# Six small norms of a Fourier layer: inverse root as a power on GpSimd

### What is the reference?

```python
x = x + L0(_gn(x))   # line attention
x = x + L1(_gn(x))   # Fourier operator with attention over time: the layer changed here
x = x + L2(_gn(x))   # triangle product
x = x + L3(_gn(x))   # triangle product
```

```python
def _inorm(x, w=None, b=None):
    mu = jnp.mean(x, axis=(-2, -1), keepdims=True)
    var = jnp.var(x, axis=(-2, -1), keepdims=True)
    y = (x - mu) * jax.lax.rsqrt(var + EPS)      # EPS = 1e-05
    if w is not None:
        y = y * w[None, :, None, None] + b[None, :, None, None]
    return y

xn  = _inorm(xa, norm1_w, norm1_b)               # norm of the layer's input
...
a   = _inorm(p + xa, attn_w, attn_b)
an  = _inorm(a, norm2_w, norm2_b)
m   = _fno_layer(an, m0cw, m0sw, H, W, inner_norm=True, act=True)
m   = _fno_layer(m, m1cw, m1sw, H, W, inner_norm=True, act=False)
out = _inorm(m, mon_w, mon_b) + a
```

### Which lines change?

In `inverse_root`, ScalarE's square root with epsilon as bias and VectorE's reciprocal are replaced by two GpSimd operations: an addition of epsilon, and a power with exponent -1/2. Epsilon and the exponent are columns of one element, broadcast over the 128 columns. The exponent's column is a new constant, loaded with the others at the start.

```diff
     c["eps"] = np.full((P, 1), EPS)
+    c["minus_half"] = np.full((P, 1), -0.5)
...
     with nc.Block() as block:
         before = step.n
 
-        @block.scalar
-        def _(act):
-            act.wait_ge(step.sem, before)
-            step(act, act.activation(temp, var, ACT.Sqrt, bias=m.consts["eps"][:, 0:1]))
-        root = step.n
-
-        @block.vector
-        def _(dve):
-            dve.wait_ge(step.sem, root)
-            step(dve, dve.reciprocal(out, temp))
+        @block.gpsimd
+        def _(pool):
+            pool.wait_ge(step.sem, before)
+            step(pool, pool.tensor_tensor(temp, var, m.consts["eps"][:, 0:1].to_broadcast([P, N]), ALU.add))
+            step(pool, pool.tensor_tensor(out, temp, m.consts["minus_half"][:, 0:1].to_broadcast([P, N]), ALU.pow))
```

### What does the profiler show before the change?

One profiled execution on the slowest core, in us unless ns is written; L12 is line 12 of the kernel. 1 busy time (PEld: TensorE's weight loads), 2 busy tenths in 40 slices (PEclk: granted clock), 3 DMA queues, 4 the chain that ended last, 5 costly groups with the idle time before them and its releaser, 6 DMA issues. The chain is left out here.

```text
span 2402.1 us, 51519 instructions
## 1 busy us (share of the span) xinstructions
PE 1869.0 (78%) x14100; PEld 1415.6 (59%) x14100; DVE 1663.9 (69%) x4126; ACT 1559.9 (65%) x3843; POOL 594.5 (25%) x653
## 2 busy tenths in 40 slices
PE   3999638677777999999879698000978886789998
PEld 2666427677766999998557576000356632357843
DVE  5777787799966888886445477776677387357246
ACT  2777513377778888887757586853866554676566
POOL 1444332155520000000600000032256421136211
PEclk9999969799999999999989899555999998899999
DMA  4000100300000000000000011531312143222057
GB/s 158 1 0 0 47 8 0 126 15 0 0 1 0 2 0 0 0 0 1 0 1 0 18 69 54 140 96 51 127 70 83 35 140 106 107 79 92 9 176 244
DMA packets 65009, 123.37 MB, mean 51 GB/s; under 512 B 10672, under 2 KB 13744, under 8 KB 63280
## 3 DMA queue, kind: packets, MB, share of 16 engines
q1 hardware_dynamic: 60624, 121.51, 14.6%
q10 hardware_dynamic: 4320, 1.09, 0.2%
HBM read 63.85 MB, written 58.72 MB: 51 GB/s over the span
## 5 line engine op out<-in xcount | busy, mean ns | idle before, releaser
L1351 PE MATMUL bank<-l_pt,X 128*128 128x128 f32 x2176 | 265.0, 275 | 0.0
L1285 DVE SCALAR_TENSOR_TENSOR X<-X 128x256 f32<-128x256 f32 x544 | 227.1, 479 | 45.9 <-ACT X L1314 45.7
L1351 PEld LDWEIGHTS bank<-l_pt,X 128*128 128x128 f32 x2176 | 253.7, 192 | 0.0
L1314 ACT ACTIVATE X<-X 128x256 f32 (+1 forms) x544 | 231.9, 500 | 3.3 <-PEq L1166 3.3
L1464 ACT ACTIVATE l_q<-X,l_pt 128x128 f32 (+1 forms) x384 | 157.2, 482 | 32.3 <-POOL l_q L1718 20.9
L1101 PE MATMUL bank<-X,l_q 128*128 128x128 f32 x1280 | 158.1, 280 | 12.5 <-DVE l_q L1022 10.5
L1101 PEld LDWEIGHTS bank<-X,l_q 128*128 128x128 f32 x1280 | 149.6, 194 | 15.3 <-DVE l_q L1022 10.8
L1393 POOL TENSOR_TENSOR Y<-Y,X 128x512 f32 x32 | 40.0, 1269 | 467.2 <-ACT X L1428 467.2
L1022 DVE SCALAR_TENSOR_TENSOR l_q<-X,l_q 128x256 f32<-128x256 f32 x288 | 147.8, 575 | 3.3 <-ACT l_q L1127 3.3
L2096 PE MATMUL bank<-l_ws_parts,l_pj_high 64*128 64x256 f32 x1024 | 127.3, 309 | 27.3 <-POOL l_pj_low L2081 13.2
L1340 PE MATMUL bank<-c_eye,X 128*128 128x128 f32 x1088 | 142.9, 275 | 6.1 <-DVE X L1285 6.1
(11 more groups left out here) (303 smaller groups left out, 5239.6 us busy)
## 6 DMA issues: line engine op xcount, KB each, us to landing
chunks_kept<-l_nz_x SPq DMA_DIRECT2D x64, 256.0 KB, 2.0
gates_kept<-l_pj_g SPq DMA_DIRECT2D x64, 256.0 KB, 2.0
l_ot_x<-chunks_kept SPq DMA_DIRECT2D x64, 256.0 KB, 3.5
l_ot_g<-gates_kept SPq DMA_DIRECT2D x64, 256.0 KB, 3.9
X<-in_x SPq DMA_DIRECT2D x4, 2048.0 KB, 14.3
x_kept<-Y SPq DMA_DIRECT2D x8, 1024.0 KB, 12.0
chunks_kept<-l_q SPq DMA_DIRECT2D x32, 256.0 KB, 2.0
l_q<-chunks_kept SPq DMA_DIRECT2D x32, 256.0 KB, 2.7
```

The costliest lines, as they stand in the source:

```text
L1285: last = dve.scalar_tensor_tensor(out=values[:, g % 2, n, :], in0=t.xs_flat[:, ds(2 * p + 1, 1), :].rearrange("p a n -> p (a n)"), scalar= ...
L1314: ins = act.activation(values[:, g % 2, n, :], t.xs_flat[:, ds(2 * p, 1), :].rearrange("p a n -> p (a n)"), ACT.Identity, scale=t.v[:, ds( ...
L1351: mm = pe.matmul(m.ps[4 + 2 * par + b][:, 0:N], v_sb[:, g % 2, b, n * P:(n + 1) * P], t.pt[:, b, 4 * g + n, :], start=(g == 0 and n == 0), ...
```

### How long did it take before?

| | before |
|---|---|
| median of 3 runs | 2403.34 us (2401.88 to 2408.96) |
| the profiled execution's own time | 2403.96 us |
| its span in the trace | 2402.1 us |
| TensorE busy | 1869.0 us (78%) |
| VectorE busy | 1663.9 us (69%) |
| ScalarE busy | 1559.9 us (65%) |
| GpSimd busy | 594.5 us (25%) |
| mean granted TensorE clock | 0.912 |

### Did it help?

| | before | after |
|---|---|---|
| median | 2404.76 us (4 runs, 2401.88 to 2408.96) | 2517.6 us (4 runs, 2516.18 to 2520.3) |
| span of the profiled execution | 2402.1 us | 2514.7 us |
| mean granted TensorE clock | 0.912 | 0.892 |
| GpSimd busy | 594.5 us | 721.4 us |

A forecast was written before the change was run, and what follows sets the result against it. The prediction took no engine as the limit, but six exposed chains of waiting operations. Adding 6 x (1.61 + X) us and removing 15.7 gave 6X - 6.1, or +26 us at X = 5.4: 2430 us, range 2403 to 2500.

The forecast's parts named there:

- the inverse root lies on the path in full: Six chains of single small operations between two stages: each operation waits for the last, so the inverse root's time adds in full.
- what comes: In each call on GpSimd: hops of 0.50 and 0.52 us, addition 0.49, step 0.1; 1.61 us plus the power, X.
- what goes: Root and reciprocal in six calls, 2.41 us each, plus one table load of 1.28 us: 15.7 us removed.
- The size of the power: GpSimd's power in each call: worked out in software, some twenty simple passes of 0.26 us, estimated at 5.4 us.
- upper case in numbers: GpSimd's power at sixty simple passes: about +90 us.
- the prediction's own sum: Over the six calls, 6 x (1.61 + X) - 15.7 = 6X - 6.1 us, X being one power.
- The +26 us: Net change over the six calls with a power of 5.4 us: 6 x 5.4 - 6.1.
- the upper bound of 2500 us: Top of the range for the whole kernel's time, 2403 to 2500 us, around a forecast of 2430.
- the break-even of 1.0 us: Power time per call at which the change costs nothing, about four simple GpSimd passes' work.
- a power worked out element by element: GpSimd's power in the six calls: would lie far above the sixty-pass case of about +90 us; no size given.
- The rival, an end that is not slower: GpSimd's power at an addition's pace, 0.49 us: 2400 us; chances: faster 0.03, within 0.3% 0.25.
- a free power: GpSimd's power costing nothing in the six calls: gains only 0.25%, so a clear gain is hardly open.

### Why was the prediction right in direction and wrong in size?

**The main cause.** The power on GpSimd takes 20.73 us for a 128 x 128 tile, six times, in stretches in which every other engine waits for it. With a product in the power's place, and all else as in the changed kernel, the time was 2393.7 us: the power alone is worth 123.9 us of the difference, more than the whole +112.8 us.

**That the inverse root lies on the path in full: right.** The prediction took the six stretches as chains in which nothing overlaps. After the change the time from the variance to the first use of its inverse root was 22.23 us in a call, of which 0.40 were the addition, 20.73 the power and about 1.1 the hand-overs, with no other engine busy.

**The terms that were read from rows: right within 0.11 us a call for what comes, 1.7 us short in all for what goes.** For the way to GpSimd, the addition, the step between two operations and the next block, the prediction had 1.61 us; measured were 22.23 - 20.73 = 1.50, the addition taking 0.40 where 0.49 was worked out from wider and narrower ones. For what goes, the prediction had 15.7 us, and the traces show 17.4. It was right that two table loads in the layer go and that a later group norm has one more, but it charged that one 1.28 us, and it costs nothing: it runs beside VectorE, and from VectorE's aggregation to the root behind the load it is 2.54 us with the load and without it. The other 0.4 us are one call that had taken 2.75 us where the prediction took 2.41 for all.

**The size of the power: wrong, and this is the step that failed.** No row showed a power on GpSimd. The prediction put it at twenty times a simple two-input pass of 0.26 us for 128 columns, 5.4 us, and took sixty such passes as its upper case in numbers, at about +90 us. The power costs 159 ns a column where the prediction had 2.05 ns for a simple pass: some 78 passes. Put into the prediction's own sum, 6 x 20.73 - 6.1 = +118 us. The +26 us and the upper bound of 2500 us both came from that one guess; no run supports the factor of twenty. The direction needed only a power above the break-even of 1.0 us, and 20.73 us is far above it. The prediction did say that a power worked out element by element would lie far above its cases, but gave that no price and no place in the range. How GpSimd works the power out, no run shows.

**What the sum leaves over.** By the traces the six calls are 116.0 us longer, and +112.8 were measured, with an interval of +110.9 to +118.1; so the calls account for the change within the noise. The stretch between the first call and the second, whose code the change does not touch, ran in 868.2 us before, in 873.2 with the new constant added and nothing else changed, and in 862.2 and 864.1 us with the inverse root on GpSimd, by power or by product. So the constant is not what shortens it; what in the move does was not isolated, and each of these figures is from one trace.

**The rival, an end that is not slower.** The prediction named one way to it, a power at the pace of an addition, and put the time there at 2400 us. The kernel with the product shows what that case is like: 2393.7 us, 0.49% below the kernel before (interval 0.32% to 0.66%). That is more than the 0.25% that the prediction allowed even to a free power: its sum missed that the second table load is saved too, and the kernel gained some 4 us outside the calls (10.1 us measured, 6.0 by the calls).

The Trainium skill, page "GPSIMD Engine Reference", section 3.1 "Elementwise — side-by-side cycle accounting", puts GpSimd's elementwise addition at about 2.6 cycles an element for each of its cores; at the 1.2 GHz that the page has for it, that is an estimate of 2.2 ns a column. This trace agrees for additions, with 2.05 ns (426 ns at 96 columns, 1478 ns at 608). The power, at 159 ns a column, lies far above that figure. The page "ScalarE: Activation LUTs", section "What it computes", advises VectorE's reciprocal and ScalarE's root for an inverse root, in place of ScalarE's own function for it, which has known accuracy issues. No run here has that function. The pair, as root and then reciprocal, took 2.41 us from the variance to the first use of its inverse root where no table was loaded, the addition and the power 22.23 us.

### What carries over to other kernels?

An operation that the trace holds no row for has to be measured by itself before a sum is built on it: two instructions of the same engine, form and shape took 0.40 and 20.73 us. Where a chain between stages is exposed, work out first the price at which a replacement breaks even (1.0 us by the prediction here), since direction may be safe even when size is not, and then let the range be as wide as the unpriced term really is. For this power on GpSimd the columns of a tile are what counts: half of them took 10.54 us where all took 20.73, and half the partitions saved nothing. A table load that moves elsewhere has to be priced where it lands: the two in the exposed chain cost 1.28 us each, the one beside VectorE's work nothing.

### What did the runs show of the hardware that was not expected?

The power's time showed no dependence on the values or on the two exponents tried: the six calls of the changed kernel lie within 20.727 and 20.739 us, on the variances of six norms, and in the kernel that gave the calls different forms an exponent of +1 took 20.727 us.

A stage changed its pace without a change in its code. In the stage that follows the first call, the waits view lists how long VectorE waited for nothing that the profile shows ("issue": us in total, times, longest us). The kernel before:

```profile
DVE l_q L879 <- issue: 5.5, 13, 0.4
```

The kernel before with the new constant alone:

```profile
DVE l_q L880 <- issue: 5.0, 12, 0.4
```

The changed kernel, and after it the kernel with products:

```profile
DVE l_q L875 <- issue: 2.0, 13, 0.2
```

```profile
DVE l_q L875 <- issue: 1.9, 12, 0.2
```

That is 3 to 3.6 us less waiting in the two kernels that have the inverse root on GpSimd, and so no reciprocal in VectorE's program ahead of this loop. Why the waits are shorter, no run here shows. A shorter wait is not a stage shortened by as much: from the first use of the first inverse root to the next stage it is 104.7 us in the kernel before, 106.5 with the constant alone, 101.9 with powers and 103.5 with products.

A second stage, the last one before the second call, changed with the clock granted to TensorE. It took 72.2 us in the kernel before, 73.8 with the constant alone, and 70.5 both with powers and with products. In its first 10.05 us the granted clock was on average 0.83, 0.66, 1.00 and 1.00 (1.00 is its higher level, 2.4 GHz, and 0.50 its lower, 1.2 GHz), and TensorE ran 72, 69, 102 and 102 matmuls in 9.2 us of busy time each. In all four TensorE had paused for 1.8 us just ahead of the stage; why the clock then fell in two of them and not in the others, no run shows.
